# The load of a later batch's x, moved behind the store of an earlier result in one engine's order of issue

**Trace summary.** One profiled execution on the slowest core, in us unless ns is written; L12 is line 12 of the kernel. 1 busy time (PEld: TensorE's weight loads), 2 busy tenths in 40 slices (PEclk: granted clock), 3 DMA queues, 4 the chain that ended last, 5 costly groups with the idle time before them and its releaser, 6 DMA issues.

```text
span 594.4 us, 13626 instructions
## 1 busy us (share of the span) xinstructions
PE 404.1 (68%) x5170; PEld 381.0 (64%) x5170; DVE 423.5 (71%) x1142; ACT 302.3 (51%) x596; POOL 384.3 (65%) x365
## 2 busy tenths in 40 slices
PE   4975746579957796679567967778577976280353
PEld 4864645569856796679456967678467965280253
DVE  7116515995599659985799659965997589867655
ACT  2651623144685367656584557636754668123511
POOL 4177776757785777767775777577876778670000
PEclk9987975877987798789788997789968987695667
DMA  7895696748967797959875996788795983321201
GB/s 243 264 337 205 166 267 172 219 138 226 279 140 251 187 242 201 299 151 258 199 230 161 271 235 147 242 210 226 194 299 149 232 222 73 73 48 11 55 1 27
DMA packets 75652, 112.13 MB, mean 189 GB/s; under 512 B 45796, under 2 KB 57798, under 8 KB 75558
## 3 DMA queue, kind: packets, MB, share of 16 engines
q1 hardware_dynamic: 64550, 87.85, 45.3%
q0 software_dynamic: 11008, 23.05, 22.9%
HBM read 101.26 MB, written 9.61 MB: 187 GB/s over the span
## 4 chain that ended last, share of the span: by engine, by line
DVE 42%; issue 16%; DMA 13%; PE 13%; POOL 10%; ACT 2%; POOLq 1%; DVEq 0%; ACTq 0%
DMA gathered<-table,quarter_index 11%; POOL gathered L525 10%; PE mid L813 4%; DVE prod L1224 3%; DMA adj_in<-in_adj_dram 3%; DVE keys L1089 3%; DVE prod L1214 2%; DVE score L1220 2%; DVE work L1344 2%; PE ring L623 2%; DVE onehot_g L1149 2%; PE mid L642 2%; PE mid L611 2%; DVE onehot_l L1149 2%; DVE work L1357 1%
## 5 line engine op out<-in xcount | busy, mean ns | idle before, releaser
L525 POOL DMA_INDIRECT gathered<-table,index x192 | 221.8, 1155 | 79.9 <-issue 51.2
L889 ACT CAST adjT<-ring 128x1536 fp8e4<-128x1536 bf16 x96 | 133.8, 1406 | 87.9 <-PE ring L623 51.8
L813 PE MATMUL mid<-x_parts,adjT 128*128 128x192 bf16 (+3 forms) x1152 | 115.4, 261 | 25.4 <-DVE x_parts L1391 24.7
L525 POOL DMA_INDIRECT gathered<-table,list_index x96 | 106.7, 1111 | 29.3 <-issue 28.0
L813 PEld LDWEIGHTS mid<-x_parts,adjT 128*128 128x128 fp8e4 (+3 forms) x1152 | 106.0, 104 | 28.6 <-DVE x_parts L1391 25.3
L623 PE MATMUL ring<-ident_bf,adj_in 128*128 128x128 bf16 (+3 forms) x1152 | 91.5, 239 | 41.0 <-DMA adj_in<-in_adj_dram 19.7
L623 PEld LDWEIGHTS ring<-ident_bf,adj_in 128*128 128x128 bf16 (+3 forms) x1152 | 82.1, 112 | 46.4 <-DMA adj_in<-in_adj_dram 22.8
L642 PE MATMUL mid<-key_mat,adjT 128*128 128x128 f16 (+1 forms) x1248 | 92.8, 230 | 13.1 <-ACT adjT L889 11.2
L642 PEld LDWEIGHTS mid<-key_mat,adjT 128*128 128x128 fp8e4 (+1 forms) x1248 | 81.2, 104 | 17.1 <-issue 10.0
L1089 DVE MAX8 keys<-mid 128x8 f32<-128x252 f32 x96 | 36.0, 416 | 44.1 <-PE mid L642 44.1
L1399 DVE TENSOR_REDUCE prod<-mid 128x128 f32<-128x384 f32 x48 | 26.4, 554 | 51.9 <-PE mid L813 51.9
(11 more groups left out here) (209 smaller groups left out, 705.5 us busy)
## 6 DMA issues: line engine op xcount, KB each, us to landing
adj_in<-in_adj_dram SPq DMA_DIRECT2D x88, 750.0 KB
table<-proj SPq DMA_DIRECT2D x8, 704.0 KB
adj_in<-in_adj_dram SPq DMA_DIRECT2D x8, 468.8 KB
gathered<-table,index POOLq DMA_INDIRECT x192
x_in<-in_x_dram SPq DMA_DIRECT2D x8, 352.0 KB
gathered<-in_x_dram SPq DMA_DIRECT2D x8, 352.0 KB
out_dram<-work SPq DMA_DIRECT2D x8, 352.0 KB
gathered<-table,list_index POOLq DMA_INDIRECT x96
```

The lines of the kernel that those rows point to most:

```text
L525: pool.indirect_dma_start(dst, None, src, bass.IndirectOffsetOnAxis(ap=index, axis=0), bounds_check=last, oob_is_err=False).then_inc(semap ...
L813: last = pe.matmul(mid[0:ROWS[t], g % 2, 256 * (t % 2):256 * (t % 2) + 3 * F], adjT[b.p][0:ROWS[c], c, P * t:P * t + ROWS[t]], x1_upper[0: ...
L889: act.copy(adjT[b.p][:, :, P * t:P * t + ROWS[t]], ring[:, t % 2, :, 0:ROWS[t]], saturate=False).then_inc(adjT_ready, 1)
```

**Old kernel.**

| | value |
|---|---|
| median of three runs | 596.18 us |
| profiled execution, own time | 596.18 us |
| profiled execution, span | 594.4 us |
| VectorE busy | 423.5 us (71%) |
| TensorE busy | 404.1 us (68%) |
| GpSimd busy | 384.3 us (65%) |
| ScalarE busy | 302.3 us (51%) |
| HBM over the span | 187 GB/s |
| chain that ended last | VectorE 42%, issue 16%, DMA 13%, TensorE 13%, GpSimd 10% |

**Computes.**

```python
# x: (8, 1500, 64), adj: (8, 1500, 1500), 4 heads of width 16
feats   = einsum('bnf,hfo->bhno', h, kernel)
f_self  = einsum('bnf,hfd->hbnd', h, attention_kernel)
f_other = einsum('bnf,hfd->hbdn', h, attention_kernel_2)
scores  = einsum('hbnd,hbdm->hbnm', f_self, f_other)
masked  = leaky_relu(a * scores, 0.2) / sqrt(16) + where(a == 0, -1e9, 0)
attn    = softmax(masked) * (a != 0)
gat     = relu(attn @ feats + bias)
x1  = layernorm(x + gat)
out = layernorm(x1 + (adj / clip(adj.sum(2), 1)) @ x1)
```

**Patch.** In SyncE's period the load of x for batch b+2 moves from ahead of its four adjacency tiles and of the store of batch b-1's y to behind both. In the first period, b = 0, there is no such store; in the last two there is no batch b+2. No transfer is added, dropped or changed in size.

```diff
                 load_residual(b)
                 if after_next:
-                    load_x(after_next)
                     load_adj(after_next, range(4))
                 if b.j:
                     store_y(batches[b.j - 1])
                 if after_next:
+                    load_x(after_next)
                     write_table(after_next)
                     load_adj(after_next, range(4, 4 + EARLY))
```

**After the run.** Run time went up by 3.8%.

The changed kernel takes 619.88 us (median of four runs, 615.4 to 625.39) where the kernel before takes 596.13 us: a ratio of 1.0383, with a 95% interval of 1.0336 to 1.0432. The forecast was 603.5 us, with a range that ended at 611 us. The ratio leaves out disturbed executions on either side, which is why it isn't quite that of the medians. The profiled execution took 619.12 us, with a span of 617.4 us: 23.0 us over the span of before.

What follows compares the result with a forecast made beforehand. VectorE's normalisation and TensorE's aggregation behind it were taken to set the time, both behind ScalarE's root and the projection copies. Three periods of 2.8 us give 8.4, less about 1, so 7.4 on 596.18: 603.5 us, between 596.5 and 611.

Steps and rivals of the forecast that it cites:

- the direction: Whole kernel: slower, 603.5 us against 596.18; chances 0.57 slower by over 1%, 0.39 within 1%, 0.04 faster.
- x is issued just when TensorE wants it and takes 4 to 5.5 us to arrive.: Load of x: issued at 316.19 us after the store, TensorE wanting it then; arrival estimated at 4 to 5.5 us.
- The root's idle 1.98 us absorbs the first part, so the norm and the aggregation start 2.8 us later.: ScalarE's root idles 1.98 us on VectorE, absorbing the first part; norm, then TensorE's aggregation, start some 2.8 us later.
- Where VectorE waits for the quarter gathers, the delay disappears into that wait; elsewhere it passes.: VectorE before the next attention: a 3.35 us gather wait hides the delay in two periods; three pass 2.8 us each.
- Nothing to be won from clearing the way for tiles and gathers.: Adjacency tiles and gathers have x out of their way; little gain, as VectorE doesn't wait for the residual and tiles come early.

Runs made afterwards that it cites:

- run 74: Not a follow-up run but a verb and a count: TensorE had run 74 small matmuls in the 5 us or so ahead of each short wait.

**Why the prediction was too low.**

The change costs 3.8% (619.88 us against 596.13 us), because the load of x now stands behind the wait for y in an in-order queue. x arrives 3.2 to 3.8 us after TensorE is ready for it, TensorE idles, and after that it projects at half clock, in four of five periods from end to end. Somewhat more than half of the loss is the late start, the rest is the clock. The forecast of 603.5 us had the direction and the late arrival of x right, and the delay behind it less than half as large as it was.

- *x is issued just when TensorE wants it and takes 4 to 5.5 us to arrive.* Right. From the start of its issue to TensorE's first use it took 4.1 to 5.1 us in the five periods.
- *The root's idle 1.98 us absorbs the first part, so the norm and the aggregation start 2.8 us later.* This is the step that failed. Counted from the start of the period, the norm began 5.2, 3.2, 5.0, 4.6 and 4.6 us later in b=1 to 5, and the aggregation 8.2, 5.3, 6.3, 6.0 and 4.7 us later, 6.1 us in the mean. Two things were wrong in the term.
  - The duration of the projection was taken as fixed. Before, its transposes and matmuls took 1.47 + 4.14 us in b=1 to 4, and 2.71 + 4.35 us in b=5, where the granted clock was still 0.50 in the transposes. In the changed kernel they took 2.71 + 7.95 us in four of the five periods, where the granted clock was 1.00 when TensorE began to idle and 0.50 when x came, and 2.71 + 4.40 us in b=2. With matmuls of constants put into that idle time, the clock stayed at 1.00, and the changed kernel took 607.95 us, 1.96% over the kernel before in place of 3.83%. In the kernel before, with nothing moved, a bare wait of 3.5 to 4.0 us on TensorE gave 616.76 us (3.58% over the kernel before) and the same wait filled with matmuls 608.39 us (2.11%). By these two pairs the clock is 1.87 or 1.47 points of the loss, some 9 to 11 us.
  - The slack was read on ScalarE, but the aggregation stands behind the projection on TensorE itself, where that slack counts for little. With the filled wait the norm was 2.0 us later than before in b=1 (it went from 23.9 to 25.9 us after the start of the period), as the slack would have it, while the aggregation was 3.5 us later. Moving the root ahead of the copies freed the norm of its wait and made the kernel slower, 637.29 us. TensorE has a slack of its own behind the projection, which took up a part of what the clock cost: in b=3 the projection ended 8.8 us later in the period and the aggregation began 6.3 us later, since the idle time before the next tile's transposes fell from 3.24 to 1.15 us.
- *Where VectorE waits for the quarter gathers, the delay disappears into that wait; elsewhere it passes.* Right in kind, and in the count of two such periods. The periods with a wait of 3.35 and 2.95 us grew by 1.5 and 3.3 us, the other three by 7.8, 4.6 and 4.6 us. The delay was larger than those waits, so a part passed there too.
- *Nothing to be won from clearing the way for tiles and gathers.* Nothing was seen to be won: a kernel with the old order of transfers and only the idle time added took 3.6% more than before, about what the change costs.

Had the sum been taken with a delay of 6.1 us in each of five periods, less 3.35 + 2.95 + 0.35 us of waits for the gathers, it would have read 5 x 6.1 - 6.65 = 23.9 us, beside the 21.9 us by which these five periods grew. The same sum by period goes some way to explain why b=1 grew by 7.8 us and b=2 by only 1.5 us: the aggregation began 8.2 us later in b=1, with no wait for a gather to take any of it up, and 5.3 us later in b=2, less 3.35 us. The delay in b=2 was smaller because the clock rose behind the transposes and the matmuls took 4.40 us. What stays open is why the clock was still at 0.50 ahead of the wait in b=2 and at 1.00 in the other four, and why TensorE idled 2.76 us between the projection and the next tile in b=1 where it idled 1.15 to 1.59 us in b=3 to 5.

**What to carry to other kernels.**

In an engine that issues transfers in order, look at what each transfer waits behind, and not at its own size: a load that needs no result should not stand behind a store that does. When a change makes TensorE wait, price the wait and then the work behind it at half clock as well, from rows of the same instructions at either level; here the second term was nearly as large as the first. Then look at what idle time stands behind that work: in b=0 of the changed kernel the projection ended 3.1 us later and the aggregation behind it began only 0.4 us later, since TensorE had idled 4.06 us between the two before, and idled 1.35 us now. And read slack on the engine that carries the work to the end of the stage: slack at a side branch that joins it protects only that branch.

**What the runs showed of the hardware.**

TensorE's clock also fell over short waits. With x issued ahead of the store's transfers, waits of 1.59, 1.91, 2.31 and 2.50 us each began at a granted clock of 1.00, and the transposes behind them ran at half clock, in 2.50 to 2.71 us in place of 1.47 us. In the 5 us or so ahead of each TensorE had run 74 small matmuls at a granted clock of 0.62 to 0.66: the clock had only just risen. A fifth wait in that kernel, of 1.76 us, began at 0.50, as did that of 3.17 us in b=2 of the changed kernel; there the slow transposes can't be put down to the wait, and in b=5 of the kernel before they took 2.71 us with no wait at all. Sixteen 128x512 matmuls (3.63 us) in the wait kept the granted clock at 1.00 in all five periods, over what was left of the wait too (1.27 us in b=1, 1.48 us in b=5).

A load of 375 KB took 13.4 us from issue to use behind four tiles of 750 KB each, and 4.1 to 5.1 us when it was issued some 12 us after them. Issuing its three transfers took SyncE 8.46 us in the first case and 2.03 us in the second (both b=3), so it seems that transfers still under way hold up the engine that issues, too; no run tested that by itself.
